# Reordering the head of a gated cross-attention block and its handover to the feed-forward stage

## What was changed

In the head, the query projection of group 1 stands ahead of the first scores and its key projection between the second and the third; five matmuls of keep_busy follow. VectorE takes the first two maxima ahead of the statistics of group 2, and its masked means and aggregation follow the split of the maxima. The weight sums go into the first loop step, their matmul (into the last two columns of ps_s) and the thresholds into the second. In the handover, ScalarE applies the first GELU ahead of the cast of group 2's transposed input; VectorE's last normalise stands ahead of that group's low part. On GpSimd the factors (ffn_scalars) of group 14 go from the last attention step to feed-forward step 0, and those of group 15 from step 1 to step 3; the residual of unit 30 stands ahead of the norm of group 3.

```diff
--- before.py
+++ after.py
@@ -400,6 +400,6 @@
             ffn_norm(1, 1)
+        residual(g * 2, 0)
         if isinstance(g, int) and g == GROUPS - 1:
             ffn_norm(3, 1)
-        residual(g * 2, 0)
-        if known(g, 1, GROUPS):
+        elif known(g, 1, GROUPS):
             ffn_scalars(g - 1, 1 - parity)
@@ -421,3 +421,5 @@
             ffn_norm(i + 4, parity)
-        if isinstance(i, int) and i == 1:
+        if isinstance(i, int) and i == 0:
+            ffn_scalars(GROUPS - 2, 0)
+        if isinstance(i, int) and i == 3:
             ffn_scalars(GROUPS - 1, 1)
@@ -532,3 +534,3 @@
             gelu(i, parity)
-        if exists(i + 2) and not (isinstance(i, int) and i == 0):
+        if exists(i + 2):
             ffn_hi(i + 2, parity)
@@ -536,4 +538,2 @@
             squares(i, parity)
-
-    ffn_hi(2, 0)
 
@@ -712,5 +712,5 @@
 
-        dve.wait_ge(s_wabs_ps, 1)
-        dve.tensor_scalar(w_thr[:, :], ps_o[:, 0:2], 1.0 / (F * P), 0.5, ALU.mult, ALU.mult)
-        dve.tensor_scalar(w_nthr[:, :], ps_o[:, 0:2], 1.0 / (F * P), -0.5, ALU.mult, ALU.mult).then_inc(s_wthr, 1)
+        dve.wait_ge(s_nmaxT_ps, 4)
+        dve.tensor_scalar(w_thr[:, :], ps_s[:, 1022:1024], 1.0 / (F * P), 0.5, ALU.mult, ALU.mult)
+        dve.tensor_scalar(w_nthr[:, :], ps_s[:, 1022:1024], 1.0 / (F * P), -0.5, ALU.mult, ALU.mult).then_inc(s_wthr, 1)
 
@@ -738,4 +738,7 @@
     dve.memset(v_b[1][:, :], 0.0).then_inc(s_vzero, 1)
-    weight_sums()
+    maxima(0, (0, 1))
     stats(2, 0)
+    maxima(0, (2, 3))
+    dve.wait_ge(s_hl0, 1)
+    split_maxima(0)
     dve.wait_ge(s_bn, 3)
@@ -743,7 +746,3 @@
     aggregate(0)
-    maxima(0, (0, 1, 2, 3))
-    dve.wait_ge(s_hl0, 1)
-    split_maxima(0)
     take_maxima(0, 0)
-    weight_thresholds()
 
@@ -768,4 +767,2 @@
             aggregate(1 - parity)
-        if isinstance(g, int) and g == 1:
-            weights_below()
         if isinstance(g, int) and g == GROUPS - 3:
@@ -774,3 +771,7 @@
             ffn_lo(1, 1)
+        if isinstance(g, int) and g == 1:
+            weight_thresholds()
         take_maxima(u + 1, 1)
+        if isinstance(g, int) and g == 1:
+            weights_below()
         normalise(u, 0, 0)
@@ -780,2 +781,4 @@
             spread_v(g + 1, 1 - parity, 0)
+        if isinstance(g, int) and g == 0:
+            weight_sums()
         if after:
@@ -798,4 +801,4 @@
     groups(dve, step, GROUPS, tail=4)
+    normalise(GROUPS * 2 - 1, 1, 1)
     ffn_lo(2, 0)
-    normalise(GROUPS * 2 - 1, 1, 1)
 
@@ -856,4 +859,2 @@
             finish(i - 2, parity)
-        if exists(i + 2) and not (isinstance(i, int) and i == 0):
-            ffn_lo(i + 2, parity)
         if isinstance(i, int) and i == 1:
@@ -862,2 +863,4 @@
             ffn_variance(GROUPS - 1, 1)
+        if exists(i + 2) and not (isinstance(i, int) and i == 0):
+            ffn_lo(i + 2, parity)
 
@@ -885,5 +888,7 @@
 
-    def project(g, parity):
-
-        for bank, (src, w, ready, done) in enumerate(((xnT, wqT, s_xT, s_q_ps), (cT[parity], wkT, s_cT, s_k_ps))):
+    def project(g, parity, banks=(0, 1)):
+
+        both = ((xnT, wqT, s_xT, s_q_ps), (cT[parity], wkT, s_cT, s_k_ps))
+        for bank in banks:
+            src, w, ready, done = both[bank]
             pe.wait_ge(ready, g + 1)
@@ -977,4 +982,5 @@
 
+        pe.wait_ge(s_hl, 4)
         pe.wait_ge(s_wabs, 1)
-        pe.matmul(ps_o[:, 0:2], ones[:, :], w_sum[:, :], start=True, stop=True).then_inc(s_wabs_ps, 1)
+        pe.matmul(ps_s[:, 1022:1024], ones[:, :], w_sum[:, :], start=True, stop=True).then_inc(s_wabs_ps, 1)
 
@@ -1016,2 +1022,3 @@
     transpose_group(1, 1, 7)
+    project(1, 1, (0,))
     pe.wait_ge(d_qm[0], 64)
@@ -1019,6 +1026,8 @@
     pe.wait_ge(s_vb, 2)
-    for a in range(HQ):
-        key_scores(0, 0, 0, a)
-    project(1, 1)
-    weight_means()
+    key_scores(0, 0, 0, 0)
+    key_scores(0, 0, 0, 1)
+    project(1, 1, (1,))
+    key_scores(0, 0, 0, 2)
+    key_scores(0, 0, 0, 3)
+    keep_busy(5)
     transpose_maxima(0)
@@ -1026,3 +1035,2 @@
     pe.wait_ge(s_pick, 1)
-    pe.wait_ge(s_wthr, 1)
 
@@ -1052,2 +1060,4 @@
         weighted_values(g, parity, 0, 0, range(HP // 2))
+        if isinstance(g, int) and g == 1:
+            weight_means()
         transpose_maxima(g * 2 + 1)
```

## The program it belongs to

```python
# x, ctx: (128, 64, 128); mask: (128, 64); 16 heads of 8; w_up (512, 128), w_down (128, 512)
def layernorm(x): return (x - mean(x)) / sqrt(var(x) + 1e-5)

def attention(query, ctx, mask):
    q, k, v = heads(query @ Wq.T + bq), heads(ctx @ Wk.T + bk), heads(ctx @ Wv.T + bv)
    s = einsum('bhqd,bhkd->bhqk', q, k) + where(mask[:, None, None, :] == 0, -1e10, 0.0)
    return merge(einsum('bhqk,bhkd->bhqd', softmax(s), v))

def ternary_linear(x, w):
    alpha = mean(abs(w))
    w_t = sign(w) * (abs(w) > 0.5 * alpha)
    return (x / (sqrt(mean(x * x)) + 1e-8)) @ w_t.T

x = x + tanh(g_xattn) * attention(layernorm(x), ctx, mask)
h = gelu(ternary_linear(layernorm(x), w_up))
return x + tanh(g_ffn) * ternary_linear(h, w_down)
```

## The kernel as it stood

| | |
|---|---|
| time, median of 3 | 388.92 us (387.68 to 393.62) |
| profiled execution: its time, its span | 391.03 us, 389.2 us |
| mean granted clock of TensorE | 0.977 |
| PE (TensorE) busy | 366.2 us (94%) |
| DVE (VectorE) busy | 301.2 us (77%) |
| POOL (GpSimd) busy | 228.1 us (59%) |
| ACT (ScalarE) busy | 218.4 us (56%) |

### Its profile

The page is one execution under the profiler, slowest core; times in us unless marked ns, Lnnn a source line. Parts: engine busy times, 40 slices in busy tenths (PEclk is TensorE's granted clock), DMA queues, the critical chain, the costliest instruction groups (busy, mean ns, idle before and its releaser), DMA issues.

```text
span 389.2 us, 16955 instructions
## 1 busy us (share of the span) xinstructions
PE 366.2 (94%) x6676; PEld 315.4 (81%) x6676; DVE 301.2 (77%) x925; ACT 218.4 (56%) x358; POOL 228.1 (59%) x304
## 2 busy tenths in 40 slices
PE   7958999999999999999999999988797999999995
PEld 6846888888888888888888888766787898989895
DVE  6886799898898898988988988884256675657666
ACT  3315656566556646656565665553671757566670
POOL 5672465855856757658558653575383656566242
PEclk9979999999999999999999999999896999999999
DMA  6623232342242242232323120100001001010102
GB/s 168 162 78 81 73 99 60 89 105 56 74 114 54 67 114 49 79 85 67 90 63 79 37 57 18 43 3 2 2 1 56 27 29 54 27 54 27 56 27 83
DMA packets 56503, 24.42 MB, mean 63 GB/s; under 512 B 28752, under 2 KB 54288, under 8 KB 56464
## 3 DMA queue, kind: packets, MB, share of 16 engines
q1 hardware_dynamic: 55072, 23.41, 23.7%
q10 hardware_dynamic: 1392, 0.46, 0.6%
HBM read 11.27 MB, written 4.19 MB: 40 GB/s over the span
## 4 chain that ended last, share of the span: by engine, by line
PE 77%; DVE 12%; issue 4%; POOL 2%; DMA 2%; ACT 1%; DVEq 1%; SPq 0%; POOLq 0%; ACTq 0%
PE ps_o L953 16%; PE ps_o L1103 14%; PE ps_s L915 10%; PE ps_q L892 8%; PE ps_q L936 7%; PE ps_q L883 3%; PE ps_s L900 3%; DVE nmax L661 3%; PE ps_q L941 2%; PE ps_s L972 2%; PE ps_s L923 2%; PE ps_q L972 2%; PE ps_q L973 2%; PE ps_q L1117 2%; PE ps_s L973 2%
## 5 line engine op out<-in xcount | busy, mean ns | idle before, releaser
L470 ACT ACTIVATE prob<-ps_q,exp_sb 128x512 f32<-128x512 f32 x128 | 92.5, 774 | 88.1 <-PE ps_q L941 79.9
L661 DVE TENSOR_REDUCE nmax<-ps_s 128x8 f32<-128x512 f32 x128 | 82.3, 685 | 8.2 <-PE ps_s L915 5.1
L953 PE MATMUL ps_o<-v_b,prob 128*64 128x54 f32 x2048 | 79.5, 226 | 0.0
L953 PEld LDWEIGHTS ps_o<-v_b,prob 128*64 128x64 f32 x2048 | 67.3, 137 | 12.8 <-issue 2.9
L1103 PE MATMUL ps_o<-wdT,h 128*128 128x128 f32 x480 | 61.7, 290 | 2.7 <-DVE ctx_in L839 2.7
L1103 PEld LDWEIGHTS ps_o<-wdT,h 128*128 128x128 f32 x480 | 59.1, 204 | 3.3 <-ACT h L522 2.7
L915 PE MATMUL ps_s<-km,qm 128*128 128x256 f32 x256 | 51.8, 319 | 5.4 <-DVE nmax L661 4.1
L915 PEld LDWEIGHTS ps_s<-km,qm 128*128 128x128 f32 x256 | 36.0, 190 | 20.0 <-DVE v_b L652 7.8
L346 POOL TENSOR_TENSOR X<-X,attn 128x256 f32 (+1 forms) x32 | 23.3, 728 | 47.2 <-DVE attn L685 46.8
L936 PE MATMUL ps_q<-qm,km 32*64 32x256 f32 x1024 | 43.1, 391 | 1.6 <-DVE w_nthr L715 0.8
L415 POOL TENSOR_TENSOR rt<-mean_sq,half_exp 128x4 f32<-128x4 f32 x16 | 27.9, 1747 | 22.3 <-DVE mean_sq L806 22.1
(11 more groups left out here) (138 smaller groups left out, 704.4 us busy)
## 6 DMA issues: line engine op xcount, KB each, us to landing
X<-in_x SPq DMA_DIRECT2D x16, 256.0 KB, 2.9
ctx_in<-in_ctx SPq DMA_DIRECT2D x16, 256.0 KB, 3.2
qm<-q SPq DMA_DIRECT2D x64, 64.0 KB, 2.1
km<-k SPq DMA_DIRECT2D x61, 64.0 KB, 2.0
out<-ctx_in SPq DMA_DIRECT2D x15, 256.0 KB, 2.3
mask_rep<-in_mask_BxS_ik SPq DMA_DIRECT2D x32, 64.0 KB, 3.1
wu_in<-in_L_ffn_w_up SPq DMA_DIRECT2D x1, 256.0 KB, 5.7
wd_in<-in_L_ffn_w_down SPq DMA_DIRECT2D x1, 256.0 KB, 6.8
```

Source lines behind the costliest of these rows:

```text
L470: act.activation(prob[:, b].rearrange("p n s -> p (n s)"), ps_q[:, 512 * b:512 * b + 512], ACT.Exp, scale=cols[:, 0:1], bias=cols[:, 1:2]) ...
L661: dve.tensor_reduce(nmax[:, :, :, a], ps_s[:, 512 * (a % 2):512 * (a % 2) + 512].rearrange("p (h b s) -> p h b s", h=2, b=UB), AX.X, ALU.m ...
L953: last = pe.matmul(ps_o[64 * b:64 * b + 64, 512 * pair + 64 * n:512 * pair + 64 * n + VW], prob[:, pair * 2 + b, n, :], v_b[parity][:, at: ...
```

## Timing with the edit

Faster: a run takes 2.8% less time than it did.

The kernel with the change takes 378.05 us (median of 4 runs, 377.69 to 378.44), where the kernel before took 388.92 us (389.85 us with a fourth run taken beside them). The ratio is 0.9716, with a 95% interval of 0.9673 to 0.9759: faster by 2.8%. The ratio leaves out the run of 393.62 us, which lies over 1.5% above the fastest of its kernel. The forecast was 375.5 us, in a range of 371.5 to 380.

The account below looks back on a forecast made before the run. TensorE, busy 94% of the span, was taken to bound the kernel. Gains of 3.5 + 3 + 1.5 + 0.5 + 4.9 = 13.4 us took 388.9 to 375.5 us, 8 times in 10 between 371.5 and 380.

Parts of the forecast that it names:

- The handover: Attention to feed-forward: with GELU first, the second up-projection starts near 271.6 instead of 274.64, gaining 3 us.
- 1.5 us of clock: Behind the handover: without the gap TensorE should keep its clock (0.66 in 275 to 280), gaining 1.5 us more.
- 0.5 us of a collision: At 262, before the feed-forward stage: maxima no longer collide with GpSimd, gaining 0.5 us.
- The factors: Feed-forward: moving the last group's factors to step 3 removes 5.4 us of wait and slow matmuls before the third down-projection.
- 0.5 us back: Feed-forward step 3: the moved factors push that step's root by about 3 us, close to its slack; 0.5 us off.
- The head: Kernel's start: earlier maxima and full-clock projections put first query scores near 27, not 31.32; about 1 us given back, gain 3.5.
- the sums cost 1.4 us in the first loop step, where VectorE has slack: First loop step: the weight sums moved out of the head take 1.4 us of VectorE's time, which has slack there.
- The forecast's way to a slower kernel: Head gap moves (1 us lost), handover gains nothing, factors stall step 3 (5.4 us): about 391; slower by over 2%: 0.01.

## Looking back

### Why the prediction came near, and where it was off

The main cause of the measured outcome is that TensorE no longer stands still where the feed-forward stage begins. With all of the change but its head part the kernel took 380.84 us, where the kernel before took 390.36 us in the runs beside it and 388.35 us in another set: 9.5 or 7.5 us less. The head's part brings the last 2.8 us, to 378.05.

**The handover (forecast 3 us, 1.5 us of clock, 0.5 us of a collision).** The prediction said that GELU ahead of the cast of group 2's input would let the second up-projection start 3 us earlier. It did: its wait fell from 3.16 to 0.16 us, and it gained 2.99 us on the work ahead of it. The first down-projection took 3.73 us at full clock instead of 4.96; with the rest up to the second one that is 1.55 us. This part alone, without the move of a norm that comes next, took 384.68 us against 388.35.

The norm of group 3 on GpSimd moved behind a residual, so it no longer runs at the same time as VectorE's subtraction for the maxima. Before, then after:

```profile
261.90 1.04 POOL L384 TENSOR_TENSOR ln_c<-X,f_mean 128x512 f32<-128x512 f32 x1
262.01 0.97 DVE L670 TENSOR_TENSOR nmax_hl<-nmax,nmax_hl 128x32 bf16<-128x32 f32 x1
263.04 0.29 PE L923 MATMUL ps_s<-ident_b,nmax_hl 128*128 128x128 bf16 x2 [1.49 <-DVE nmax_hl L670]
...
259.68 0.19 DVE L670 TENSOR_TENSOR nmax_hl<-nmax,nmax_hl 128x32 bf16<-128x32 f32 x1
...
259.93 0.28 PE L928 MATMUL ps_s<-ident_b,nmax_hl 128*128 128x128 bf16 x2 [0.72 <-DVE nmax_hl L670]
```

The subtraction took 0.97 us and takes 0.19, and TensorE gained 0.76 us there. In the five other kernels without that move TensorE's wait stayed at 1.47 to 1.50 us, in the one other with it it was 0.71 us. The Trainium skill's page "SBUF — State Buffer" (section "Who interferes with whom") says that VectorE and GpSimd share a pair of ports under an exclusive lock, and that a VectorE instruction with two inputs in SBUF contends with a GpSimd instruction that reads SBUF. The trace agrees: both inputs of the slow instruction lie in SBUF, and it ended 0.04 us after GpSimd's.

**The factors (forecast 5.4 us, 0.5 us back).** The prediction said that the last group's factors on GpSimd stand in front of the first root (the square root of the mean square that the scale needs), that this makes the third down-projection wait, and that feed-forward step 3 has nearly enough slack for them. The third down-projection's wait of 2.67 us is gone and it takes 3.84 instead of 6.62 us; the fifth waits 0.57 us. With that one line moved alone the same wait went and the same small one came (0.56 us), and with the handover's part alone the wait of 2.67 us stayed, so the factors were its cause. In the median the line alone gave only 1.6 us (386.78 against 388.35): its runs spread from 384.75 to 388.9.

**The head (forecast 3.5 us).** The mechanism was right: VectorE's maxima came too late, and with them first the query scores start at 26.68 (forecast: near 27) instead of 31.32. TensorE's new wait for group 2's mix, which GpSimd prepares, was 1.29 us (forecast: about 1). The step that missed is "the sums cost 1.4 us in the first loop step, where VectorE has slack". The lines of that step after:

```profile
36.31 0.69 DVE L708 TENSOR_REDUCE w_sum<-wu_in 128x1 f32<-128x512 f32 x1
36.92 0.68 DVE L709 TENSOR_REDUCE w_sum<-wd_in 128x1 f32<-128x512 f32 x1
...
38.37 1.10 PE L920 MATMUL ps_s<-km,qm 128*128 128x256 f32 x4
```

The two sums (36.31 to 37.60) stand ahead of two maxima, TensorE's scores behind them took 1.10 us where they took 0.74 before, and 0.37 us were lost; the matmul with the means costs 0.24 us more in the next step, and of the 4.64 us at the query scores 2.35 us are left at 258. The head was worth 2.8 us by the runs with and without it, 0.7 us less than forecast.

**The low clock.** In the profile before, TensorE's granted clock fell from 1.00 to 0.50, 2.4 to 1.2 GHz, in three places where it had stood still: after 3.45 us in the head, after 3.16 us before the second up-projection, and after 2.67 us before the third down-projection. The prediction took it that without the gaps the clock stays up, and it did. How surely a gap brings a fall differs between the three. In the head it fell in all four traces that have the gap (3.32 to 3.45 us), and in neither of the two in which idle matmuls fill it, where the first projection took 1.08 us instead of 1.94 and the query scores came 1.7 us earlier: there the stand-still is shown to be the cause. Before the second up-projection it fell in three traces and not in a fourth with the same 3.16 us; before the third down-projection likewise, where the three took 6.62, 5.44 and 5.34 us and the fourth, with a wait of 2.65 us that nothing filled, 3.81. For these two the one trace with filled gaps agrees, at full clock, but proves little by itself. With all three gaps filled a fall came near 263 us instead, behind a wait of 1.50 us. The Trainium skill's page "TensorE: Matmul & The Clock Gate" (section "Part 1: The HAM clock gate") says that a gate passes only some of the clock's pulses, by how busy the engine has lately been; the trace agrees, with 0.50 as its lower level.

The times say what the clock is worth. With the three gaps filled and no wait of the feed-forward stage shortened the kernel took 385.74 us, 4.6 us less than in the runs beside it (390.36) and 2.6 us less than in another set (388.35). Its one run with a mean clock of 1.000 took 385.03 us, so most of the 7.0 us from there to 378.05 must be waits.

**The sum (forecast 13.4 us, measured 10.9 us).** Between the two profiled executions the difference is 12.6 us (391.03 to 378.44), 0.8 us from the forecast. Its terms, by the start of the same work in both: the head 2.35 us (forecast 3.5, and 0.35 us of the shortfall stand ahead of the changed work), the collision 0.76 (0.5), the second up-projection's wait 2.99 (3), the clock behind it 1.55 (1.5), the factors 4.89 (4.9). Between the medians it is 10.9: the terms came from one execution of 391.03 us with the clock low in all three places (mean 0.977), while the sum was taken from the median of 388.92. Other runs of the kernel before, at 0.984 to 0.990, take 386.65 to 387.82 us. A term that is mostly clock should have been weighed by how often the clock falls.

The forecast's way to a slower kernel, about 391 us, does not add up from its own terms: 1 us lost in the head, nothing gained in the handover and a stall of 5.4 us that only changes its place give about 390 from 388.9. None of the three came about.

**What no one term told.** Handover, factors and head alone gave 3.7, 1.6 and 0.6 us by the medians, 5.9 in sum; together they give 10 to 12. In the traces each alone took away its own wait and left the others as they were, so the waits do add up; what does not is the clock. With the head part alone the runs go from 385.12 us at a mean clock of 0.994 to 390.04 at 0.977, with the line of the factors alone from 384.75 to 388.9; with the handover's part alone they stay within 1.2 us. With the feed-forward gaps gone the head part is worth 2.8 us. Where the clock fell in the executions without a trace, and so why the head part alone gave nothing in the median, stays open.

### What to carry to other kernels

List every place where TensorE stands still for some microseconds and the granted clock just behind it; each costs its wait and, in part of the executions, a stretch of matmuls at half speed (here 6.62 us instead of 3.84). Look behind such a wait for work of another engine that is merely early: the sums of weights needed much later, the cast for a later group, the factors of the last group needed ten steps on. Judge a change that removes one of several such gaps by its traces as well as its medians, since the gaps left can hide its gain.

### What the runs showed that was not expected

- The spread of the times goes with that of the clock: 386.65 to 392.19 us with the three gaps (27 runs at mean clocks of 0.973 to 0.990), 385.03 to 386.31 with them filled by idle matmuls, 377.69 to 378.44 with them gone.
- The mean clock alone does not tell the time: the changed kernel took 378.44 and 377.69 us at 0.999, and 377.73 and 378.36 at 0.993 and 0.991. Perhaps a fall costs only where TensorE is what others wait for; no run here tests that.
- 33 matmuls whose results nobody reads made the kernel 1.1% faster (ratio 0.9891, 0.9825 to 0.9957) without shortening a wait of the feed-forward stage.
- The same wait of TensorE does not always bring the clock down: behind 2.65 to 2.68 us of it the third down-projection took 6.62, 5.44, 5.34 and 3.81 us in four executions.
